# Post-norm recurrent layer: f32 first loads cast on VectorE, contiguous inputs, later residual loads, squares and their additions a slot sooner

**Profile.** One profiled execution on the slowest core, in us unless ns is written; L12 is line 12 of the kernel. 1 busy time (PEld: TensorE's weight loads), 2 busy tenths in 40 slices (PEclk: granted clock), 3 DMA queues, 4 the chain that ended last, 5 costly groups with the idle time before them and its releaser, 6 DMA issues.

```text
span 748.3 us, 11955 instructions; the slowest of 8 cores (746.2 to 748.3 us)
## 1 busy us (share of the span) xinstructions
PE 703.1 (94%) x3209; PEld 322.4 (43%) x3271; DVE 493.5 (66%) x485; ACT 440.1 (59%) x664; POOL 373.4 (50%) x384
## 2 busy tenths in 40 slices
PE   7799999999897989999798999999999999999994
PEld 2344444444343434444343444444444444444463
DVE  0234446777676767869685758768485867768467
ACT  1244355546363635575368759485966949595653
POOL 9154766668484857849473160705225160604332
PEclk9999999999999999999899999999999999999998
DMA  8999218585659486946115061331507051341123
GB/s 119 175 174 183 69 57 140 139 161 129 165 93 218 105 196 131 246 86 182 43 53 187 1 181 45 127 99 57 170 1 226 1 168 59 110 116 46 67 113 114
DMA packets 38993, 88.91 MB, mean 119 GB/s; under 512 B 3600, under 2 KB 5648, under 8 KB 37136
## 3 DMA queue, kind: packets, MB, share of 16 engines
q1 hardware_dynamic: 31152, 67.17, 30.6%
q0 software_dynamic: 7776, 20.97, 18.1%
HBM read 75.55 MB, written 33.55 MB: 146 GB/s over the span
## 4 chain that ended last, share of the span: by engine, by line
PE 77%; issue 6%; DVE 6%; POOL 4%; DMA 4%; ACT 2%; DVEq 0%; ACTq 0%; POOLq 0%
PE b L783 39%; PE b L759 35%; DMA wdb<-wd 4%; DVE acc L594 2%; PE b L817 1%; POOL z L327 1%; POOL aa L317 1%; DVE zqs L598 1%; PE psm L792 1%; PE psq L794 1%; DVE zq L589 1%; ACT kab L452 0%; ACT aa L412 0%; DVE z L580 0%; DVE sg L552 0%
## 5 line engine op out<-in xcount | busy, mean ns | idle before, releaser
L317 POOL TENSOR_SCALAR aa<-aa 128x512 f32<-128x512 f32 x64 | 48.1, 752 | 115.3 <-ACT aa L412 111.8
L564 DVE TENSOR_TENSOR_SCAN z<-aa,carry,sg 128x512 f32<-128x512 f32 x48 | 65.9, 1373 | 58.8 <-POOL carry L324 37.5
L327 POOL TENSOR_TENSOR z<-z,xres 128x512 f32<-128x512 f32 x48 | 96.2, 2005 | 10.3 <-POOL carry L324 9.9
L783 PE MATMUL b<-kab,wob 128*128 128x512 bf16 x439 | 97.4, 379 | 0.5
L759 PE MATMUL b<-xbf,wgb 128*128 128x512 bf16 x370 | 93.0, 394 | 1.6 <-DMA wgb<-wg 1.3
L342 POOL TENSOR_TENSOR r<-r,y1a 128x512 f32<-128x512 f32 x32 | 37.2, 1183 | 114.9 <-DVE r L629 114.8
L552 DVE TENSOR_TENSOR sg<-sg,b 128x512 f32<-128x512 f32 x64 | 43.6, 681 | 73.4 <-ACT b L409 73.4
L759 PE MATMUL b<-xbf,wdb 128*128 128x512 bf16 x370 | 88.2, 379 | 2.7 <-DMA wdb<-wd 2.4
L759 PE MATMUL b<-xbf,wvb 128*128 128x512 bf16 x364 | 88.3, 381 | 0.6
L445 ACT ACTIVATE rl<-b 128x512 f32<-128x512 f32 x64 | 37.9, 593 | 75.2 <-PE b L783 62.6
L412 ACT ACTIVATE aa<-b,bpk_s 128x512 f32<-128x512 f32 x64 | 44.1, 688 | 50.3 <-PE b L759 49.0
(11 more groups left out here) (118 smaller groups left out, 1200.4 us busy)
## 6 DMA issues: line engine op xcount, KB each, us to landing
xres<-xt SPq DMA_DIRECT2D x64, 256.0 KB, 6.3
yt<-r SPq DMA_DIRECT2D x14, 1024.0 KB, 4.5
y1d<-z SPq DMA_DIRECT2D x12, 1024.0 KB, 6.0
z<-y1d SPq DMA_DIRECT2D x32, 256.5 KB, 6.9
y1a<-y1d SPq DMA_DIRECT2D x24, 256.5 KB, 7.7
xbf<-xt POOLq DMA_DIRECT2D x10, 512.0 KB, 11.1
wgb<-wg POOLq DMA_DIRECT2D x8, 256.0 KB, 35.4
wvb<-wv POOLq DMA_DIRECT2D x8, 256.0 KB, 36.6
```

What stands on the lines that cost most here:

```text
L317: g.tensor_scalar(out=ring(aa, u, 2), in0=ring(aa, u, 2), scalar1=0.998, scalar2=0.001, op0=ALU.mult, op1=ALU.add).then_inc(s_aff, 1)
L327: g.tensor_tensor(out=zb, in0=zb, in1=ring(xres, u, 4), op=ALU.add).then_inc(s_z, 1)
L564: v.tensor_tensor_scan(out=zcols(t, k, k + 1), data0=ring(aa, u, 2), data1=ring(sg, u, 2), initial=carry[:, k:k + 1], op0=ALU.mult, op1=AL ...
L783: mm = p.matmul(out=bank[gidx % 6][:, :], lhsT=wt(w, k, kc), rhs=blk(rhs, kc), start=(kc == 0), stop=(kc == NB - 1))
```

**Timings so far.**

- time, median of 3 runs: 750.74 us (749.88 to 752.46)
- profiled execution: its time, its span: 749.86 us, 748.3 us
- granted TensorE clock, mean of the core shown: 0.979
- TensorE matmuls: 703.1 us, 94%
- VectorE, ScalarE, GpSimd: 493.5, 440.1, 373.4 us (66, 59, 50%)
- filler matmuls before the first trio: from 2.06 us, for 10.49 us
- first trio matmul: at 13.86 us
- all DMA: 88.91 MB, mean 119 GB/s

**Task.**

```python
g = x @ Wg + bg; v = x @ Wv + bv; d = x @ Wd + bd      # x: 8 x 4096 x 1024, f32
a = 0.001 + 0.998 * sigmoid(d)
h[t] = a[t] * h[t-1] + sigmoid(g)[t] * tanh(v)[t]      # scan over the sequence
y1 = layernorm(x + h)
prev = y1 shifted by one position
xr = mu_r * y1 + (1 - mu_r) * prev;  xk = mu_k * y1 + (1 - mu_k) * prev
out = sigmoid(xr @ W_r.T) * (relu(xk @ W_k.T) ** 2 @ W_v.T)
y = layernorm(y1 + out)
```

**Patch.** x and the six weights are laid out in HBM so that each loaded slice is one contiguous stretch. x tiles 0 and 1 and the first slice of wg, wv and wd are loaded in f32 by SyncE's queue into buffers that are not yet in use (`y1a`, `wrb`, `wob`), and VectorE casts them to bf16 block by block. The residual of these two tiles is read from those f32 copies, so the residual loads begin with the 17th unit. GpSimd issues weight slices 1 to 3 after block 3 of x tile 1 has landed, slices 4 to 7 in its first four slots and x tile 2 in the fifth; its x loads have four pieces in place of two. Squares and the three additions of the first stage move, mostly by one slot; the statistics of tile 0 move from slot 18 to 19.

```diff
@@ -27,8 +27,8 @@
 END = NSLOT
 
 
-STAT_AT = {0: 18, 1: 25, 2: 31, 3: 37}
-STAT_AT.update({t: 8 * t + 11 for t in range(4, T)})
+STAT_AT = {0: 19, 1: 25, 2: 31, 3: 37, 4: 43}
+STAT_AT.update({t: 8 * t + 11 for t in range(5, T)})
 STAT_AT.update({T + t: NU + 8 * t + (11 if t < T - 2 else 10) for t in range(T - 1)})
 Q_STATS = {s: q for q, s in STAT_AT.items()}
 Q_FIRST = {s + 1: q for q, s in STAT_AT.items()}
@@ -44,16 +44,18 @@
 ADD2_AT = {}
 ADD3_AT = {}
 for t in range(T):
+    at = STAT_AT[t]
     free = STAT_AT[t - 1] + 1 if t else 0
+    squares = (4, 8, 15, 16) if t == 0 else (at - 5, at - 5, at - 4, at - 3) if t < 5 else (at - 8, at - 6, at - 3, at - 3)
     for k in range(4):
         SUM_AT.setdefault(max(free, UIDX[(t, 4 + k)] + 1), []).append((t, k))
-        SQ_AT.setdefault(max(free, UIDX[(t, 2 * k + 1)] + 2) if k < 2 else STAT_AT[t] - 5 + k, []).append((t, k))
+        SQ_AT.setdefault(squares[k], []).append((t, k))
         if t < LAST:
             SUM_AT.setdefault(NU + 8 * t + 8, []).append((T + t, k))
             SQ_AT.setdefault(NU + 8 * t + (7, 8, 9, 9)[k], []).append((T + t, k))
-    ADD1_AT[STAT_AT[t] - 3] = t
-    ADD2_AT[STAT_AT[t] - 1] = t
-    ADD3_AT[STAT_AT[t]] = t
+    ADD1_AT[at - 4 if t < 5 else at - 3] = t
+    ADD2_AT[at - 2] = t
+    ADD3_AT[at - 1] = t
     if t < LAST:
         ADD1_AT[NU + 8 * t + 8] = T + t
         ADD2_AT[STAT_AT[T + t] - 1] = T + t
@@ -77,13 +79,13 @@
-    xt = nc.dram_tensor("xt", [T, 128, NB * N], F32, kind="ExternalInput").ap()
-    wg_d = nc.dram_tensor("wg", [128, 8192], F32, kind="ExternalInput").ap()
...
+    xt = nc.dram_tensor("xt", [T, 4, 128, 2 * N], F32, kind="ExternalInput").ap()
+    wg_d = nc.dram_tensor("wg", [NB, 128, 1024], F32, kind="ExternalInput").ap()
...
@@ -161,6 +165,8 @@
 
         zx = wkb[:, :].bitcast(F32)
         zqb = zq[:, :].bitcast(BF16)
+        xf = [y1a[:, 0:NB * N], wrb[:, :].bitcast(F32)]
+        wf = wob[:, :].bitcast(F32)
         y1buf = [y1a, z1]
         xk = [xra, xbf[1]]
         xr = [xbf[0], xrb]
@@ -219,13 +225,21 @@
 
         @block.sync
         def _(sp):
+            def load_first(t):
+                for k in range(NB):
+                    sp.dma_start(out=xf[t][:, k * N:(k + 1) * N],
+                                 in_=xt[t, k // 2][:, (k % 2) * N:(k % 2 + 1) * N]).then_inc(s_xf[t][k], 16)
+
+            load_first(0)
+            for gi, w in enumerate((wg_d, wv_d, wd_d)):
+                sp.dma_start(out=wf[:, gi * 1024:(gi + 1) * 1024], in_=w[0]).then_inc(s_wf[gi], 16)
             sp.dma_start(out=bpk[:, :], in_=bpk_d).then_inc(s_bpk, 16)
+            load_first(1)
 
             def load_res(u):
                 t, k = UNITS[u]
-                if u >= 4:
-                    sp.wait_ge(s_z, u - 3)
-                sp.dma_start(out=ring(xres, u, 4), in_=xt[t][:, k * N:(k + 1) * N]).then_inc(s_xres[u % 4], 16)
+                sp.wait_ge(s_z, u - 3 if u >= 20 else u - 11)
+                sp.dma_start(out=ring(xres, u, 4), in_=xt[t, k // 2][:, (k % 2) * N:(k % 2 + 1) * N]).then_inc(s_xres[u % 4], 16)
 
             def load_y1(t, k):
                 b, n = ZUSE[t]
@@ -253,11 +267,8 @@
                     sp.dma_start(out=yt[q - T][:, 4 * h * N:(4 * h + 4) * N],
                                  in_=zcols(q, 4 * h, 4 * h + 4)).then_inc(s_yo[(q - T) % 2][h], 16)
 
-            sp.wait_ge(s_wa[0][2], 16)
-            for u in range(3):
-                load_res(u)
             for s in range(END):
-                if s + 3 < NU:
+                if 16 <= s + 3 < NU:
                     load_res(s + 3)
                 if s in Q_THIRD:
                     store(Q_THIRD[s], 0)
@@ -291,26 +302,19 @@
                 if t >= 3:
                     last = UIDX[(t - 3, NB - 1)]
                     g.wait_ge(s_trio, 3 * last + 3)
-                g.dma_start(out=xin[t % 3][:, 4 * h * N:(4 * h + 4) * N],
-                            in_=xt[t][:, 4 * h * N:(4 * h + 4) * N]).then_inc(s_xbf[t % 3], 16)
+                for c in (2 * h, 2 * h + 1):
+                    g.dma_start(out=xin[t % 3][:, 2 * c * N:(2 * c + 2) * N],
+                                in_=xt[t, c]).then_inc(s_xbf[t % 3], 16)
 
             def load_wa(k):
                 cols = slice(k * 1024, (k + 1) * 1024)
-                g.dma_start(out=wgb[:, cols], in_=wg_d[:, cols]).then_inc(s_wa[k][0], 16)
-                g.dma_start(out=wvb[:, cols], in_=wv_d[:, cols]).then_inc(s_wa[k][1], 16)
-                g.dma_start(out=wdb[:, cols], in_=wd_d[:, cols]).then_inc(s_wa[k][2], 16)
-
-            load_x(0, 0)
-            load_x(0, 1)
-            load_wa(0)
-            for c in range(4):
-                g.dma_start(out=xbf[1][:, 2 * c * N:2 * (c + 1) * N],
-                            in_=xt[1][:, 2 * c * N:2 * (c + 1) * N]).then_inc(s_x1[c], 16)
-            for k in range(1, NB):
+                g.dma_start(out=wgb[:, cols], in_=wg_d[k]).then_inc(s_wa[k][0], 16)
+                g.dma_start(out=wvb[:, cols], in_=wv_d[k]).then_inc(s_wa[k][1], 16)
+                g.dma_start(out=wdb[:, cols], in_=wd_d[k]).then_inc(s_wa[k][2], 16)
+
+            g.wait_ge(s_xf[1][3], 16)
+            for k in range(1, 4):
                 load_wa(k)
-                if k == 4:
-                    load_x(2, 0)
-                    load_x(2, 1)
 
             def affine(u):
                 g.wait_ge(s_sd, u + 1)
@@ -323,8 +327,12 @@
                 zb = zcols(t, k, k + 1)
                 g.tensor_copy(out=carry[:, k:k + 1], in_=zb[:, N - 1:N]).then_inc(s_car, 1)
                 g.wait_ge(s_car, u + 1)
-                g.wait_ge(s_xres[u % 4], 16 * (u // 4 + 1))
-                g.tensor_tensor(out=zb, in0=zb, in1=ring(xres, u, 4), op=ALU.add).then_inc(s_z, 1)
+                if t < 2:
+                    residual = blk(xf[t], k)
+                else:
+                    g.wait_ge(s_xres[u % 4], 16 * (u // 4 - 3))
+                    residual = ring(xres, u, 4)
+                g.tensor_tensor(out=zb, in0=zb, in1=residual, op=ALU.add).then_inc(s_z, 1)
 
             def pair_sum(q, k):
                 if q < T:
@@ -353,6 +361,11 @@
                             res_add(t, i - 16)
                 for q, k in SUM_AT.get(s, ()):
                     pair_sum(q, k)
+                if s < 4:
+                    load_wa(4 + s)
+                if s == 4:
+                    load_x(2, 0)
+                    load_x(2, 1)
                 if s in (16, 17, 25, 33, 41):
                     t = {16: 3, 17: 4, 25: 5, 33: 6, 41: 7}[s]
                     load_x(t, 0)
@@ -365,14 +378,16 @@
                     of, c = W_AT[s]
                     cols_c = slice(c * 2048, (c + 1) * 2048)
                     if of == 0:
-                        g.dma_start(out=wrb[:, cols_c], in_=wr_d[:, cols_c]).then_inc(s_wr, 16)
+                        if c == 0:
+                            g.wait_ge(s_z, 16)
+                        g.dma_start(out=wrb[:, cols_c].rearrange("p (k n) -> p k n", k=2), in_=wr_d[2 * c:2 * c + 2].rearrange("k p n -> p k n")).then_inc(s_wr, 16)
                     elif of == 1:
...
@@ -538,12 +553,22 @@
             v.memset(zs[:, 0:N], 0.0).then_inc(s_const, 1)
             v.memset(carry[:, :], 0.0).then_inc(s_const, 1)
             v.memset(eps[:, :], EPS).then_inc(s_const, 1)
+            for k in range(NB):
+                v.wait_ge(s_xf[0][k], 16)
+                v.tensor_copy(out=blk(xbf[0], k), in_=blk(xf[0], k)).then_inc(s_xc[0], 1)
+            for gi, w in enumerate((wgb, wvb, wdb)):
+                v.wait_ge(s_wf[gi], 16)
+                v.tensor_copy(out=w[:, 0:1024], in_=wf[:, gi * 1024:(gi + 1) * 1024]).then_inc(s_wc, 1)
             v.wait_ge(s_bpk, 16)
             v.wait_ge(s_const, 4)
 
             v.tensor_scalar(out=omu[:, :], in0=bpk[:, 24:40], scalar1=-1.0, scalar2=1.0,
                             op0=ALU.mult, op1=ALU.add).then_inc(s_omu, 1)
             v.wait_ge(s_omu, 1)
+
+            for k in range(NB):
+                v.wait_ge(s_xf[1][k], 16)
+                v.tensor_copy(out=blk(xbf[1], k), in_=blk(xf[1], k)).then_inc(s_xc[1], 1)
 
             def product(u):
                 b = 3 * (u % 2)
@@ -738,21 +763,24 @@
             def trio(u):
                 t, k = UNITS[u]
                 b = 3 * (u % 2)
-                if t != 1:
-                    p.wait_ge(s_xbf[t % 3], 32 * (t // 3 + (t % 3 != 1)))
+                if t == 0:
+                    p.wait_ge(s_xc[0], NB)
+                elif t >= 2:
+                    p.wait_ge(s_xbf[t % 3], 64 * (t // 3 + (t % 3 == 2)))
                 elif k == 0:
-                    for c in range(4):
-                        p.wait_ge(s_x1[c], 16)
+                    for kc in range(NB):
+                        p.wait_ge(s_xc[1], kc + 1)
                         for gi, w in enumerate((wgb, wvb, wdb)):
-                            p.wait_ge(s_wa[0][gi], 16)
-                            for kc in (2 * c, 2 * c + 1):
```

(36 more changed lines are left out.)

**Estimate beforehand.** The prediction took the kernel as bound by TensorE, busy 703 of 748 us. Start 3, waits 15 and clock 4 us sum to 22 us off 750.7, about 729 us, range 718 to 742.

**After the run.** The kernel now needs 4.0% less time.

The changed kernel takes 721.17 us (720.96 to 722.39); the ratio to the kernel before is 0.9601 (95% interval 0.9578 to 0.9624), so about 30 us are gone. The profiled execution has a span of 719.3 us, 29.0 us less than before, and a mean granted clock of 0.992 on the core shown in place of 0.979. Of 20 further executions of the kernel before, 4 fell into a slower state with a lower granted clock on one or both halves of the chip; the ratios of all runs here leave such executions out.

The account below looks back on a forecast made before the run.

Parts of the forecast that it names:

- last two additions: Recurrence stage, VectorE: the last two additions stand in the slot where the sum is wanted, shown by the chain at 316 us.
- one slot of 24 matmuls: Recurrence stage: one slot takes 5.3 us, longer than the longest stop; VectorE is busy 87 of 120 us, leaving room.
- The waits for zqs: Recurrence stage: TensorE waits 22.0 us in 8 stops for summed squares on VectorE; 15 us of this taken as gain.
- the clock: Between 180 and 420 us: granted clock 0.96 costs 9.6 us, some right behind the stops; 4 us taken as gain.
- held back part of the gain: Recurrence stage: only 15 us of waits and 4 us of clock taken, as the second addition will itself stall at times.
- The case for a slower kernel: Earlier additions wait for squares and hold up products on VectorE, so stops only move; start loses 6 us: 757 us, chance 0.10.
- The start: First loads, before gapless matmuls at 35.22 us: another queue without competing residual loads, same bytes, casts following; 3 us gained.
- The 7 us: Between 13.86 and 35.22 us: 64 matmuls need 14 us, so 7 us are waiting.

**Why the prediction came out right, and where its sizes were off.**

The forecast was 729 us with a range of 718 to 742, and the kernel takes 721 us. The main cause of the gain is the one that it named: the last addition of the squared sums and its fold to zqs (the forecast's "last two additions", L594 and L598) stood on VectorE in the very slot in which TensorE wants the sum. Moving only these two by one slot in the kernel before takes it from 750.6 to 725.2 us; moving the three additions gives 722.1 us; moving squares and additions gives 722.3 us; the whole change gives 720 to 721 us.

- That one slot of 24 matmuls, 5.3 us, is longer than the longest stop of 4.7 us and that VectorE has room was right. The waits for zqs fell from 22.0 to 4.4 us. The forecast took 15 us of them; it was 17.6 us.
- The term that was mis-sized most is the clock: 4 us were taken of the 9.6 us that the granted clock of 0.96 between 180 and 420 us stands for. With filler matmuls in the five long stops and nothing sooner, the kernel before fell from 750.8 to 743.4 us, so 7.1 us (5.9 to 8.2) hung on these five stops; in the changed kernel the clock is 1.00 in that whole stretch. In the profile before, the clock is 0.80 to 0.86 right behind the stops of 2.9 to 4.7 us and 1.00 behind those of 1.4 and 1.7 us, so most of that loss could have been put down to the stops. The Trainium skill, "TensorE: Matmul & The Clock Gate", Part 1, says that the throttled clock is the default and that activity releases it. The traces agree: behind the third and the seventh statistics the clock is 0.84 and 0.80 after an idle stop and 1.00 after a stop filled with matmuls.
- The forecast held back part of the gain because the second addition, now right behind the last square, would itself stall. With the three additions moved alone it does wait, 13.8 us in place of 7.1 us, and yet that kernel is as fast as the one with the squares moved too: VectorE can wait there without holding up TensorE, whose waits for products are 0.2 us in all. In the changed kernel it waits 6.6 us. The case for a slower kernel rested on this wait and on a start that loses 6 us, and fell with both.
- The start was put at 3 us. On the core shown the wd matmuls of the second block, from which the matmuls run without gaps, begin at 33.09 us in place of 35.22 us, 2.1 us sooner; the mean over the 8 cores is 2.8 us. How much of this lead reaches the end hangs on the stops. With the slots of before, all the new loads together leave the time where it was (750.8 us, ratio 1.0006 with an interval of 0.9993 to 1.0019): TensorE waits 23.9 us for zqs in place of 22.0 us, and a lead of 3.1 us at the second statistics, mean over the cores, is 0.4 us at the fifth. With the slots moved, the mean span of the cores is 717.0 to 717.5 us with the new loads and 718.9 to 719.5 us with the old ones, so 1.4 to 2.5 us arrive. The forecast added the 3 us without this condition; that they came out nearly right is owed to the other half of the change, which took the stops away.
- Why the lead is no longer than that can be read from the traces: the bytes are the same and come no faster. From 4 to 20 us the casting loads wrote 149 GB/s in bf16, which is 298 GB/s read in f32; from 3 to 20 us the f32 loads moved 277 GB/s. On the core shown the first trio even starts later, at 14.69 us in place of 13.86 us, as it waits 1.8 us for the cast of its weights (2.6 to 3.4 us on the other seven). TensorE then waits 2.2 us for weight slice 1, which is issued only at 22.35 us, and the granted clock is 0.67 from 28.0 to 33.1 us behind that wait. In the same execution the three cores that waited at most 0.2 us for that slice ended 2.1 to 3.7 us before the other five. The 7 us that the forecast counted as waiting at the start of the kernel before are 5.4 us of waits and, for the rest, a clock of 0.77 from 27.7 to 35.2 us. No run tried the layout, the casts or the late residual loads one by one.

The terms as measured: 17.6 us of waits, 7 to 10 us of clock and 1.4 to 2.5 us of start give 26 to 30 us, and the two spans differ by 29.0 us. The 8 us by which the forecast fell short lie in the waits and above all in the clock.

**What to carry to other kernels.**

Where an in-order engine makes a value that TensorE waits for, look first at which instructions stand ahead of it in that engine's order and at the slot it is folded in: one addition and its fold, moved by one slot, were worth 25 us here, and the new first loads some 2 us, and none of it while the stops stood. Price a stop of TensorE at its length plus the low clock behind it, which the clock column and the matmul count of the next stretch show. A lead that is won ahead of a stage paced by another engine is added to the sum only when that stage's stops are gone.

**What the runs showed of the hardware.**

The clock's share was larger than thought: 61 matmuls without any use, put into five stops, made the kernel 7.1 us faster. In the profiled executions all 8 cores were at work and TensorE was busy for 94 to 96% of the span, and yet the granted clock was 1.00 from 36 to 600 us in the changed kernel, and in the kernel before from 36 to 180 us and from 420 to 600 us, outside the stage with the long stops; 49 matmuls of 512 columns took 10.74 us there.

A cast of a 128x512 block from f32 to bf16 on VectorE took 0.43 us. For all 19 casts at the start TensorE waited 2.2 us on the core shown, 1.8 us of it before the first trio.

By the Trainium skill, "DMA: Bandwidth & Descriptors", section "SWDGE vs HWDGE vs iDMA", only loads issued from GpSimd can cast on the way, which is why f32 loads by SyncE's queue need them. No run here tries a casting load from another queue.
